# One PSUM bank per head for both score passes, moved replication, memsets and taps, and one tap product on VectorE instead of TensorE

## The edit

Both score passes of a head use the same bank, one for each of the 8 heads; the coarse output's replication goes to bank 0 and ahead of `scores_b(3)`, and waits for the first exponential. The banks of CONV, ZMAP, XT2, GATE, PV and Y are renamed to suit. `lower(0, 0)` goes ahead of `scores_a(2)`, and the wait for two exponentials ahead of `lower(2, 0)` goes. VectorE's three memsets go behind the row maxima. ScalarE takes the mean of the pointwise weight ahead of the stacked copies, and GpSimd computes the tap weights ahead of `xo_diag`. In the convolution the product (1, 6), that is chunk 1 and tap 6, goes from TensorE to VectorE, VectorE's steps alternate between chunks, and ScalarE's product is (0, 7) instead of (1, 7), which VectorE now takes first.

```diff
--- before.py
+++ after.py
@@ -48,9 +48,9 @@
 
 
 PE_TAPS = [4, 1, 3, 6, 0]
-PE_STEPS = [(1, 4), (0, 1), (1, 1), (0, 4), (0, 3), (0, 6), (0, 0), (1, 6), (0, None), (1, 3), (1, 0), (1, None)]
-DVE_STEPS = [(0, 7), (0, 5), (0, 2), (1, 5), (0, 8), (1, 8), (1, 2)]
-ACT_STEP = (1, 7)
+PE_STEPS = [(1, 4), (0, 1), (1, 1), (0, 4), (0, 3), (0, 6), (0, 0), (1, 3), (0, None), (1, 0), (1, None)]
+DVE_STEPS = [(1, 7), (0, 5), (1, 5), (0, 2), (1, 8), (0, 8), (1, 2), (1, 6)]
+ACT_STEP = (0, 7)
 
 
 WARM_START, WARM_RSTD, WARM_TURN, WARM_HEAD, WARM_MAP, WARM_NORM, WARM_NORM_LAST, WARM_ROUND = 9, 1, 1, 1, 1, 5, 2, 1
@@ -184,12 +184,12 @@
 
         XT, POOLED, COARSE, VPROJ = (4, 5), 1, 6, 7
         KQ, STACK = (2, 3), (4, 5, 2, 3)
-        SCORE_A, SCORE_B, PV = (0, 1, 4, 5, 2, 3, 6, 7), (0, 1, 4, 5, 0, 1, 2, 3), (7, 4)
+        SCORES, REPLICA, PV = (0, 1, 4, 5, 2, 3, 6, 7), 0, (1, 4)
         VC_AT, SC_AT = TOK, 2 * NWIN
-        CONV, ZMAP = (0, 1), (COARSE, 3)
-        XT2, GATE, UP = (6, 7), 0, (2, 3, 4, 5)
-
-        Y = [(0, 0), (1, 1), (6, 6), (7, UP[0])]
+        CONV, ZMAP = (6, 7), (2, 3)
+        XT2, GATE, UP = (0, 1), 6, (2, 3, 4, 5)
+
+        Y = [(6, 6), (7, 7), (0, 0), (1, UP[0])]
         WARM_FIRST, WARM_LATER = 7, 5
 
         x_in = [sem(f"x_in_{c}") for c in range(CHUNKS)]
@@ -293,10 +293,6 @@
                 nc.gpsimd.tensor_scalar(x_mid[:, c, 0:C], xs[:, c, :], mean_var[:, c, 0:1], None, ALU.subtract).then_inc(x_centred, 1)
             nc.gpsimd.tensor_copy(x_mid[:, :, AT_MEAN:COLS], mean_var[:, :, 0:1]).then_inc(x_columns, 1)
 
-            pool.wait_ge(xo_scaled, 1)
-            pool.wait_ge(ind_in, 16)
-            nc.gpsimd.tensor_tensor(xo_diag[:, :, :], xo_own[:, :, :], own_head.unsqueeze(2).to_broadcast([P, HEADS, D]),
-                                    ALU.mult).then_inc(xo_done, 1)
             pool.wait_ge(small_in, 16)
             pool.wait_ge(pw_mean_done, 1)
             nc.gpsimd.tensor_scalar(pw_mid[:, 0:C], pw_sb, pw_mid[:, AT_MEAN:COLS], None, ALU.subtract).then_inc(pw_centred, 1)
@@ -305,6 +301,10 @@
             for n, k in enumerate(PE_TAPS):
                 nc.gpsimd.tensor_scalar(tap_w[:, n, :], pw_mid[0:C, :], small_sb[0:C, S_DW + k:S_DW + k + 1], None,
                                         ALU.mult).then_inc(taps_ready, 1)
+            pool.wait_ge(xo_scaled, 1)
+            pool.wait_ge(ind_in, 16)
+            nc.gpsimd.tensor_tensor(xo_diag[:, :, :], xo_own[:, :, :], own_head.unsqueeze(2).to_broadcast([P, HEADS, D]),
+                                    ALU.mult).then_inc(xo_done, 1)
 
             pool.wait_ge(w1_in, 16)
             for e in range(EXPERTS):
@@ -353,7 +353,7 @@
 
             def exp_chunks(h, some):
                 act.wait_ge(b_psum, h + 1)
-                scores = bank(SCORE_B[h]).rearrange("p (c q) -> p c q", c=CHUNKS)
+                scores = bank(SCORES[h]).rearrange("p (c q) -> p c q", c=CHUNKS)
                 nc.scalar.activation(probs[:, h, some, :], scores[:, some, :], ACT.Exp, scale=SCALE).then_inc(exp_done, 1)
 
             def exps(h):
@@ -365,6 +365,8 @@
             act.wait_ge(top_neg_done, 1)
             nc.scalar.activation(ec[:, :], bank(COARSE)[:, SC_AT:SC_AT + NWIN], ACT.Exp, bias=top_neg[:, 0:1], scale=COARSE_SCALE,
                                  accum_out=ec_sum[:, 0:1]).then_inc(ec_done, 1)
+            act.wait_ge(small_in, 16)
+            nc.scalar.activation(pw_part[:, :], pw_sb, ACT.Copy, scale=1.0 / C, accum_out=pw_mid[:, AT_MEAN:COLS]).then_inc(pw_mean_done, 1)
             stacked(0)
             stacked(1)
 
@@ -374,8 +376,6 @@
             act.wait_ge(xo_psum, 1)
             nc.scalar.activation(xo_own[:, :, :].rearrange("p h d -> p (h d)"), bank(COARSE)[:, 0:C], ACT.Identity,
                                  scale=ec_rec[:, 0:1]).then_inc(xo_scaled, 1)
-            act.wait_ge(small_in, 16)
-            nc.scalar.activation(pw_part[:, :], pw_sb, ACT.Copy, scale=1.0 / C, accum_out=pw_mid[:, AT_MEAN:COLS]).then_inc(pw_mean_done, 1)
             for h in range(HEADS - 2):
                 exps(h)
 
@@ -494,24 +494,24 @@
             nc.vector.tensor_copy(ecT[:, :], bank(COARSE)[0:NWIN, 0:P]).then_inc(ecT_done, 1)
             dve.wait_ge(ec_done, 1)
             nc.vector.reciprocal(ec_rec[:, :], ec_sum[:, :]).then_inc(ec_rec_done, 1)
+
+            def maxima(h, heads):
+                dve.wait_ge(a_psum, h + heads)
+                some = ps[:, SCORES[h]:SCORES[h] + heads, :].rearrange("p b (c k) -> p (b c) k", c=CHUNKS)
+                nc.vector.tensor_reduce(row_max[:, h:h + heads, :].rearrange("p h c -> p (h c)"), some, AX.X, ALU.max).then_inc(a_max, heads)
+
+            for t in range(PAIRS):
+                maxima(2 * t, 2)
             nc.vector.memset(z_mid[:, :, :], 0.0).then_inc(z_zero, 1)
             nc.vector.memset(z_left[:, :, :], 0.0).then_inc(z_zero, 1)
             nc.vector.memset(g_prob[:, :, :], -1.0).then_inc(g_set, 1)
 
-            def maxima(h, heads):
-                dve.wait_ge(a_psum, h + heads)
-                some = ps[:, SCORE_A[h]:SCORE_A[h] + heads, :].rearrange("p b (c k) -> p (b c) k", c=CHUNKS)
-                nc.vector.tensor_reduce(row_max[:, h:h + heads, :].rearrange("p h c -> p (h c)"), some, AX.X, ALU.max).then_inc(a_max, heads)
-
-            for t in range(PAIRS):
-                maxima(2 * t, 2)
-
             dve.wait_ge(rep_psum, 1)
             dve.wait_ge(upc_in, 16)
             dve.wait_ge(upb_in, 16)
-            nc.vector.tensor_tensor(up_a[:, :], bank(COARSE)[:, 0:C], upc_sb[:, U_W:U_W + C], ALU.mult).then_inc(up_a_done, 1)
+            nc.vector.tensor_tensor(up_a[:, :], bank(REPLICA)[:, 0:C], upc_sb[:, U_W:U_W + C], ALU.mult).then_inc(up_a_done, 1)
             rows = slice(0, TAPS_B * NWIN)
-            nc.vector.tensor_tensor(upb_sb[rows, B_W:B_W + C], bank(COARSE)[rows, P:P + C], upb_sb[rows, B_W:B_W + C],
+            nc.vector.tensor_tensor(upb_sb[rows, B_W:B_W + C], bank(REPLICA)[rows, P:P + C], upb_sb[rows, B_W:B_W + C],
                                     ALU.mult).then_inc(up_a_done, 1)
 
 
@@ -712,7 +712,7 @@
                 for c in range(CHUNKS):
                     for h in (2 * t, 2 * t + 1):
                         rows, _ = head_rows(h)
-                        ins = nc.tensor.matmul(bank(SCORE_A[h])[:, TOK * c:TOK * c + TOK], kq_st[rows, t, 1, P * c:P * c + P],
+                        ins = nc.tensor.matmul(bank(SCORES[h])[:, TOK * c:TOK * c + TOK], kq_st[rows, t, 1, P * c:P * c + P],
                                                kq_st[rows, t, 0, :], start=True, stop=True)
                         if c == CHUNKS - 1:
                             ins.then_inc(a_psum, 1)
@@ -722,7 +722,7 @@
                 for c in range(CHUNKS):
                     for h in (2 * t, 2 * t + 1):
                         at = HALF * ((h + 1 - own) % 2)
-                        dst = bank(SCORE_B[h]).rearrange("p (c q) -> p c q", c=CHUNKS)
+                        dst = bank(SCORES[h]).rearrange("p (c q) -> p c q", c=CHUNKS)
                         ins = nc.tensor.matmul(dst[:, :, P * c + at:P * c + at + HALF], row_max[at:at + HALF, h, c:c + 1].to_broadcast([HALF, P]),
                                                neg_ident[at:at + HALF, at:at + HALF].unsqueeze(1).to_broadcast([HALF, CHUNKS, HALF]),
                                                start=(c == 0 and not own), stop=False, skip_group_check=True)
@@ -736,7 +736,7 @@
                 for c in range(CHUNKS):
                     for h in (2 * t, 2 * t + 1):
                         rows, _ = head_rows(h)
-                        ins = nc.tensor.matmul(bank(SCORE_B[h])[:, TOK * c:TOK * c + TOK], kq_st[rows, t, 0, P * c:P * c + P],
+                        ins = nc.tensor.matmul(bank(SCORES[h])[:, TOK * c:TOK * c + TOK], kq_st[rows, t, 0, P * c:P * c + P],
                                                kq_st[rows, t, 1, :], start=False, stop=True, skip_group_check=True)
                         if c == CHUNKS - 1:
                             ins.then_inc(b_psum, 1)
@@ -769,11 +769,11 @@
             pe.wait_ge(ecT_done, 1)
             pe.wait_ge(vc_done, 1)
             nc.tensor.matmul(bank(COARSE)[:, 0:C], ecT[:, :], vc[:, :], start=True, stop=True).then_inc(xo_psum, 1)
-            pe.wait_ge(kq_ready, PAIRS)
-            scores_a(2)
             pe.wait_ge(neg_ready, 1)
             pe.wait_ge(a_max, 2)
             lower(0, 0)
+            pe.wait_ge(kq_ready, PAIRS)
+            scores_a(2)
             scores_b(0)
             pe.wait_ge(a_max, 4)
             lower(1, 0)
@@ -782,18 +782,18 @@
             scores_a(3)
             scores_b(1)
             pe.wait_ge(a_max, 6)
-            pe.wait_ge(exp_done, 2)
             lower(2, 0)
             scores_b(2)
             pe.wait_ge(a_max, HEADS)
             lower(3, 0)
-            scores_b(3)
             pe.wait_ge(xo_done, 1)
             pe.wait_ge(upc_in, 16)
+            pe.wait_ge(exp_done, 1)
```

(5 more changed lines are left out.)

## What the kernel has to compute

```python
qkv = (xc @ qkv_w.T)                     # xc: means of 4x4 windows, 16 of them
attn = einsum('bhqd,bhkd->bhqk', q, k) * scale
_, indices = top_k(attn, 4)              # 4 windows for each window and head
xo = softmax(attn) @ v                   # coarse output
a2 = softmax(Qw @ Kg.T * scale)          # fine attention, keys of the 4 chosen windows
yo = a2 @ Vg
xn = dwconv3x3(repeat(xo, 4x4), dwx_w, dwx_b)
z = 0.5 * xn + 0.5 * yo
z = dwconv3x3(z, dw_w, dw_b)             # nine taps, by channel
x = x + z @ pw_w.T + pw_b
t = layernorm(x)
x = x + sum_e gate_e * (gelu(t @ w1[e] + b1[e]) @ w2[e] + b2[e])   # top 2 of 4 experts
```

## Baseline

| what | value |
|---|---|
| time, median of 3 runs | 42.03 us (42.03 to 42.11) |
| the profiled execution's own time | 42.2 us |
| its span on the slowest core (core 6) | 40.5 us (cores 39.8 to 40.5) |
| busy of the span: PE, PEld, DVE, ACT, POOL | 91%, 74%, 62%, 51%, 46% |
| chain that ended last, by engine | PE 89%, ACT 3%, issue 1%, DVE 1% |
| granted TensorE clock, slowest core | 1.000 |
| the last pointwise product of the convolution on PE | 25.64 to 25.86 us |
| tap products on PE (L834), in the chain | 23.20 to 24.97, and 25.19 to 25.64 us |

### Its profile

The page is one execution under the profiler, slowest core; times in us unless marked ns, Lnnn a source line. Parts: engine busy times, 40 slices in busy tenths (PEclk is TensorE's granted clock), DMA queues, the critical chain, the costliest instruction groups (busy, mean ns, idle before and its releaser), DMA issues.

```text
span 40.5 us, 897 instructions; the slowest of 8 cores (39.8 to 40.5 us)
## 1 busy us (share of the span) xinstructions
PE 36.9 (91%) x306; PEld 30.0 (74%) x306; DVE 25.3 (62%) x98; ACT 20.7 (51%) x55; POOL 18.5 (46%) x37
## 2 busy tenths in 40 slices
PE   1999999999999997999999999999999999999600
PEld 1243478996777894779599899737999999999500
DVE  0868677288999999204444597095510789996500
ACT  0391370467877479698030599624693355333000
POOL 3997650596000799999999800550079000000000
PEclk9999999999999999999999999999999999999999
DMA  0190649997989950100000000000000000000021
GB/s 0 16 157 7 125 54 209 213 145 159 289 220 238 255 193 20 24 0 0 0 0 0 0 0 8 16 0 0 0 0 0 0 0 0 0 0 0 0 57 40
DMA packets 1828, 2.47 MB, mean 61 GB/s; under 512 B 720, under 2 KB 1584, under 8 KB 1824
## 3 DMA queue, kind: packets, MB, share of 16 engines
q1 hardware_dynamic: 1616, 2.34, 26.0%
q10 hardware_dynamic: 208, 0.09, 1.4%
HBM read 2.33 MB, written 0.10 MB: 60 GB/s over the span
## 4 chain that ended last, share of the span: by engine, by line
PE 89%; ACT 3%; issue 1%; DVE 1%
PE ps L637 17%; PE ps L877 13%; PE ps L726 6%; PE ps L834 5%; PE ps L748 4%; PE ps L865 4%; PE ps L666 4%; PE ps L866 3%; PE ps L868 3%; PE ps L673 3%; PE ps L715 3%; ACT probs L357 3%; PE ps L739 2%; PE ps L806 2%; PE ps L756 1%; PE ps L675 1%
## 5 line engine op out<-in xcount | busy, mean ns | idle before, releaser
L637 PE MATMUL ps<-const-bfloat16-1.0 128*128 128x512 bf16 (+2 forms) x21 | 7.7, 494 | 0.8 <-PEq L990 0.8
L877 PE MATMUL ps<-w_sb,hid 128*128 128x96 f32 x48 | 6.6, 269 | 0.0
L417 ACT ACTIVATE hid<-ps 128x256 f32<-128x256 f32 x12 | 4.5, 383 | 3.7 <-PE ps L868 3.7
L877 PEld LDWEIGHTS ps<-w_sb,hid 128*128 128x128 f32 x48 | 6.1, 191 | 0.0
L637 PEld LDWEIGHTS ps<-const-bfloat16-1.0 128*128 128x128 bf16 x21 | 2.7, 131 | 3.4 <-issue 2.8
L357 ACT ACTIVATE probs<-ps 128x512 f32<-128x512 f32 (+1 forms) x10 | 4.4, 512 | 1.1 <-PE ps L739 1.1
L504 DVE TENSOR_REDUCE row_max<-ps 128x4 fp32r<-128x1024 f32 x4 | 4.6, 1206 | 0.0
L865 PE MATMUL ps<-t_hi,w_hi 97*128 97x256 f32 x12 | 4.2, 353 | 0.0
L314 POOL TENSOR_TENSOR w_lo<-w_sb,w_hi 97x384 fp32r<-97x384 f32 x4 | 4.0, 1001 | 0.3
L726 PE MATMUL ps<-neg_ident,row_max 64*128 64x128 f32 x32 | 3.3, 283 | 0.4 <-ACT probs L357 0.2
L866 PE MATMUL ps<-t_hi,w_lo 97*128 97x256 f32 x12 | 3.3, 281 | 0.0
(11 more groups left out here) (163 smaller groups left out, 82.9 us busy)
## 6 DMA issues: line engine op xcount, KB each, us to landing
w_sb<-in_w SPq DMA_DIRECT2D x1, 672.0 KB, 8.3
w_sb<-in_w SPq DMA_DIRECT2D x1, 576.0 KB, 9.0
upc_sb<-in_upc SPq DMA_DIRECT2D x1, 248.0 KB, 4.3
b_sb<-in_b SPq DMA_DIRECT2D x1, 192.0 KB, 9.0
choose_b<-in_choose SPq DMA_DIRECT2D x1, 112.0 KB, 3.2
ind_b<-in_ind SPq DMA_DIRECT2D x1, 104.0 KB, 2.1
small_sb<-in_small SPq DMA_DIRECT2D x1, 103.7 KB, 3.4
out<-acc SPq DMA_DIRECT2D x2, 48.0 KB, 1.5
```

Source lines behind the costliest of these rows:

```text
L417: nc.scalar.activation(hid[:, n, :], bank(UP[n % len(UP)])[:, 0:TOK], ACT.Gelu).then_inc(hid_done, 1)
L637: nc.tensor.matmul(bank(k)[:, 0:blocks * P], ones(P), ones(blocks * P), start=True, stop=True)
L877: ins = nc.tensor.matmul(bank(Y[e][c])[:, C * c:C * c + C], hid[:, n, P * c:P * c + P], w2_sb[:, n, :], start=(j == 0 and (c == 0 or Y[e][ ...
```

## Timing with the edit

New time over old: 0.9965, so close to no change.

The changed kernel took 41.96 us (median of 13 runs, 41.84 to 42.05) beside 42.11 us for the kernel before on the same chip; the ratio is 0.9965, with a 95% interval of 0.9949 to 0.9980. One of the 13 executions of the kernel before took 52.4 us, and such slow ones are left out of every ratio here. The profiled span of the slowest core is 40.2 us, and the busy shares are 91% PE, 63% DVE, 52% ACT and 46% POOL, nearly as before.

What follows compares the result with a forecast made beforehand. TensorE was taken as the bound, idling only for row maxima or exponentials freeing banks. Weighing 0.75 us earlier, 0.7 by TensorE's own work, and convolution nothing or 0.1 gave 42.03 - 0.7 = 41.35, taken as 41.4 us, range 41.1 to 41.8.

Steps and rivals of the forecast that it cites:

- the maxima bound TensorE, and would still do so: Score pass: TensorE bounds the kernel, idling only for VectorE's row maxima or for ScalarE's exponentials to free banks 0 and 1.
- the maxima end 0.2 us earlier: Row maxima on VectorE: with the memsets behind them, reductions start near 11.62 and end near 16.2, saving 0.2 us.
- the last lowering gains another 0.36 us: Last pair's lowering: with a bank per head it starts about 0.1 us after the last maxima instead of 0.46.
- the replication, placed in the drain between the halves of the last lowering, saves 0.22 us: Last lowering to weighing: replication fills one of three drains of 0.2, so 1.57 us shrink to 1.35.
- the exponentials just keep up: End of the score pass: ScalarE's exponentials just keep up with weighing starting near 17.65, 0.75 us earlier.
- TensorE's idle time agrees with the sum (0.3 and two drains): Check on TensorE's own work: it loses 0.3 us of idle time and two drains, 0.7 in all.
- the convolution gives nothing, or 0.1: Convolution: TensorE loses a 0.22 us product, VectorE gets an eighth step; its steps take 2.5 to 2.7, gaining 0.1 at best.
- early tap and w1 work on GpSimd might stretch the reductions: Slower case: reductions stretch and VectorE's chunk 1 arrives last, losing 0.25 us in the convolution, 42.3 us; chance of slower 0.05.

## Afterwards

### Why the prediction was wrong

The score pass ends like this, in TensorE's order. The lowering of the last pair puts the negated row maxima into the score banks, as four small products for each of two halves, and the second half waits until the first has drained. Then come the last scores, which ScalarE turns into exponentials, and the weighing of the values with them. The replication of the coarse output stood between the scores and the weighing before, and stands between the two halves of the lowering in the changed kernel.

The main cause: in the changed kernel the end of the score pass is still set by VectorE's row maxima, four reductions of 1.2 us without a gap, and these ended only 0.11 us earlier. With the maxima taken over every other key, and nothing else changed, the kernel took 0.9827 of the time before instead of 0.9965, 0.55 us less. The prediction knew this limit and priced wrongly what stands behind it. The wait that the new banks removed lay mostly in the maxima's shadow: with that wait alone put back into the changed kernel it took 1.0015 of the time before, and 0.14 us more in the trace, where the prediction had 0.36. The replication, moved to fill a drain, was to save 0.22 us and lost 0.05.

**That the maxima bound TensorE, and would still do so.** Right. In the changed kernel the last maxima are done at 16.13 us, and the last lowering's first product starts at 16.18.

**That the maxima end 0.2 us earlier, since the memsets no longer stand ahead of them.** Half of it. The first reduction started 0.28 us after the first scores' end before (11.53 to 11.81). In the changed kernel that is 0.14 (11.37 to 11.51), and not 0.09 as assumed. The four reductions then take 4.62 us instead of 4.59, and 0.11 is left at the end, in every run with the memsets moved.

**That the last lowering gains another 0.36 us, because it need not wait for banks.** This is the step that failed most, together with the next. Its 0.46 us between the last maxima and the last lowering was read from the chain, whose row starts at 16.86 us, when the scores of pair 2 had ended. The lowering's first product had started at 16.70, 0.30 us after the maxima. In the changed kernel it starts 0.05 after them, so 0.25 was there to gain. And the prediction put the price of starting out of a wait at nothing. The kernel before entered the lowering in full flow behind the scores of pair 2, and its first half took 0.33 us, from 16.70 to 17.04; in the changed kernel it starts out of the wait for the maxima and takes 0.44, from 16.18 to 16.62. That leaves 0.15 us, and the run with the bank wait put back says 0.14. The run with shorter maxima is the counter-proof: where nothing was waited for, the half took 0.33 us again.

**That the replication, placed in the drain between the halves of the last lowering, saves 0.22 us.** Wrong. Moved back behind the last scores, with nothing else changed, it gives 0.05 us; moved alone in the kernel before, it costs 0.06. Filling the drain did help: the second half of the lowering ends 0.53 us after the first half where they stand back to back, and 0.37 after the replication where that lies between them. This is 0.16 us, not 0.22, for the second half takes 0.44 us from its first product to its last in both places. It seems to pay for a switch now. In the chain, groups of four half-array products (64 rows) take 0.17 to 0.26 us, or 0.29 for scores, behind others of their kind, and 0.37 and 0.43 behind a full-array product; the scores at 13.32 us (0.29) and at 10.94 us (0.43) of the changed kernel show the two. By the Trainium skill, page "TensorEngine Tiling (Array Packing)", section "Key Properties", changing the tiling mode drains TensorE; the trace agrees with about 0.15 us for each such group. No run changed the array layout alone. What the 0.16 us gave, the replication took at its new place. It costs 0.66 us between the halves, where behind the scores it had added about 0.52 (an estimate from the two traces: 2.39 us from the last scores to the end of the weighing with it, 1.87 without it and without a wait). A part of that is overlap: before, the replication's last product started at 18.27 us, when the weighing's first ones had been running since 18.19.

**That the exponentials just keep up.** Wrong by about 0.07 us. The replication used to stand between the last scores and the weighing, and gave the four last exponentials, 1.21 us, that time. In the changed kernel they begin at 17.97 us, 0.10 after the weighing's first product, and its weight loads wait twice for them, 0.6 us in total. Most of that costs nothing, since the products still have work: they start in groups of four, 0.22 us apart. Only the last eight come late, by 0.05, and the last four by another 0.02. So 0.16 saved, less 0.14 for the dearer place of the replication, less 0.07 for the exponentials, is the 0.05 us that the move lost.

**That TensorE's idle time agrees with the sum (0.3 and two drains).** The check looked independent and was not. The drains did vanish, the waits on its own lowering fall from 0.6 to 0.2 us in total, and new gaps came in their stead: 0.13 us before the first lowering, a refill out of each wait for maxima, a switch around the replication. Idle time removed is no gain while another engine sets the moment.

**That the convolution gives nothing, or 0.1.** It lost 0.05 us up to its last product and 0.08 up to the last expert product, by the run with the old step lists. The mechanism was foreseen in part: the second step on VectorE waited 0.21 us for ScalarE's opening product, and an eighth came on top, and the steps took 2.48 us where 2.5 to 2.7 were forecast. What was left out is how TensorE meets their end. Each of its pointwise product pairs now starts 0.05 us after VectorE's last step on its chunk (24.41 to 24.46, and 25.04 to 25.09). They move TensorE on by 0.33 and 0.41 us, where they took 0.22 each, which is more than the 0.22 of the product that was taken away. That these are refills behind VectorE's last steps is read from the moments, and was not tested by itself.

**That early tap and w1 work on GpSimd might stretch the reductions.** It hardly mattered. They took 1217 ns on average, 1206 before, with the w1 split running beside the later ones; no run tells whether these 0.03 us in all are GpSimd's doing.

The sum, up to the last expert product and by the eight-core medians: 0.11 from the maxima, 0.14 from the bank wait, less 0.05 for the replication's move, less 0.08 for the convolution, gives 0.12 us, where the changed kernel is 0.13 ahead; its whole time is 0.15 us shorter. All but the first term were measured by a run that undid that part alone.

### What to carry to other kernels

When a change takes one of two waits away, price it by how much later it ended than the other, less a restart: here the bank wait looked like 0.46 us after the maxima, held TensorE for 0.30, and was worth 0.14. Take the moment from the first product in the timeline and not from the chain, whose row starts where the piece before it ended; a row can also lack products that ran beside the piece before, as the weighing's, with 30 of 32. A group of products in flow is shorter than the same group behind a wait, so a step can't be moved from one place to the other at its old length. Before filling a gap with work from a later place, ask what that work was covering there, and what it overlapped with; the replication hid exponentials, and filled its gap at the price of what seems to be a switch between array layouts.

### What the runs showed of the hardware

From the start of the first to the end of the last, four half-array products of 128 columns took 0.33 us in flow, and 0.44 behind a full-array product as well as out of a wait for VectorE; that a start out of a wait costs another 0.11 was not expected. On VectorE, a convolution step that waits for the step just before it, on the same chunk, started 0.37 us after that one (24.40 to 24.76 us in the kernel before, 24.33 to 24.70 in the changed one). A step on the other chunk, which waits for the step before the last, started 0.26 us after its predecessor (24.14 to 24.40), before that had ended. Behind its second step the old list has two steps that follow one on the same chunk, and the new list has one. So the alternation saved 0.11 us, less than the 0.21 us wait that its order brought. A reduction of 1024 elements a row took 1.2 us and one of 512 took 0.69.
